# A running maximum in PSUM, a second add on GpSimd and no ones at the start, in a two-layer cross-attention kernel

## Chip, cores and metric

The kernel runs on the 8 cores of one Trainium2 chip, one item of the batch on each core, with no communication between them. The metric is the device time of the slowest core in microseconds.

## What is computed

Each core holds 56 query rows of 256 columns and 1500 context rows of 128 columns. The reference, cut to what the change touches:

```
# layer 0, cross-attention (16 heads of 128 columns)
q = rmsnorm(layernorm(x) @ Wq, gq)        # 56 rows
k = rmsnorm(ctx @ Wk, gk)                 # 1500 rows, every key divided by its root mean square
out0 = softmax(q @ k.T / sqrt(128)) @ (ctx @ Wv) @ Wo
x = x + out0
# layer 0, feed-forward with ternary weights; layer 1, cross-attention with a mask;
# layer 1, mixture of 8 experts (2 chosen) and shared experts
```

The keys' root mean square needs the sum of the squares of each key over its 128 columns: 1500 rows times 16 heads.

## The kernel before, in words

The context is cut into KT = 12 tiles of KP = 125 rows, taken in PAIRS = 6 pairs. The 16 heads of a layer go in NG = 4 units of HG = 4 heads, so a unit has QG = 224 columns (4 heads of 56 queries). Units 0 to 3 are layer 0, units 4 to 7 layer 1. Each engine has its own list of instructions, written out by hand; semaphores join them, and an engine executes its list strictly in order.

Keys are made in groups of 4 heads, LEAD = 2 groups ahead of the scores: groups 0 and 1 in a preamble, group 2 during unit 0, group 3 during unit 1. Group g has its tile pairs numbered j = 6g to 6g + 5. For each pair

- TensorE multiplies context by key weights (`keys`, line 550), each product as three half-precision ones of high and low parts,
- ScalarE squares the result from PSUM into SBUF (`square`, line 1008),
- GpSimd adds the upper 64 of each head's 128 squares to the lower 64, from pair 6 on (`key_half`, line 442),
- VectorE sums what is left, 128 columns a head for pairs 0 to 5 and 64 after that (`key_sum`, line 1339).

After the six pairs of a group VectorE makes the variance (`key_var`, line 1345), ScalarE a logarithm, an exponential and a square (`key_r0`), and VectorE two small steps that make the reciprocal root exact (`key_newton`, lines 1350 and 1351). The square goes to a place in a PSUM bank, `key_correction(g)`.

In a unit, step p of six: TensorE multiplies queries by context for two tiles (`scores`, line 594) into one of two PSUM banks; VectorE scales them with the keys' reciprocal roots into SBUF (`score`, line 1368), sums the squares of a pair of group u + 2, and takes the running maximum over the tiles (`max_step`, lines 1387 to 1393). The first maximum, at p = 1, has two tiles of scores as its inputs, the later ones the running maximum and one tile; at p = 5 it goes in halves and ends in the tile `macc` in SBUF. The place of the running maximum is `macc` in units 0 and 1 and a PSUM bank from unit 2 on (`running_max`, line 296). TensorE transposes `macc` (`max_T`), VectorE reduces it (`max_column`, line 1397), TensorE spreads it (`max_spread`) and VectorE and GpSimd subtract it from the scores in the next unit (line 1405 and line 435). ScalarE takes the exponentials (line 1019) and TensorE the weighted averages of the context (line 625), one unit behind the scores.

The orders that matter around the change:

- VectorE in unit 0, step p: score, sum of pair 10 + p at p = 0 and 1, the variance of group 1 at p = 1, sum of pair 11 + p from p = 1 on, maximum; at p = 1 then three steps on the second half of the queries, at p = 3 the low half of the last group of key weights (`wk_low(3)`, line 1470) and of the folded queries, at p = 4 `key_newton(1)`. Behind p = 5 stand the sum of pair 17 and the variance of group 2. Unit 1 begins with its score of p = 0, the two steps on the mask (lines 1512 and 1514) and the score of p = 1.
- GpSimd: the low halves of query and folded weights (line 415) and the adds of pairs 6 to 11 in the preamble, the adds of pairs 12 to 17 in unit 0, those of pairs 18 to 23 with two subtractions in unit 1, then the low halves of many weights.
- ScalarE doesn't begin the squares of pair j before VectorE has summed pair j - 3, since three buffers are shared (`squares`).
- TensorE begins with `warm_up(7, ...)`, seven products of a 128x128 tile of ones that nobody reads (line 530), then transposes the normalised x (line 525), does seven more and begins the keys of group 0.
- The loads are issued by SyncE in one row at the start; ScalarE makes the high halves of the weights as they land (lines 977, 981 and 1190), between its squares.

Of the kernel before, what the change touches and what calls it, by code (L numbers as in the profile page):

```python
# [12 lines left out]
ALU = mybir.AluOpType  # L13
# [9 lines left out]
H, HD, KV1 = 16, 128, 8  # L23
KP, KT = 125, 12
KK = DM // 128
HG = 4
NG = H // HG
QG = HG * T
PAIRS = KT // 2
LEAD = 2  # L30
# [33 lines left out]
def build(nc, x, xtg, ctxn, ctxt, mask, wq0, wk0, wkt0, wv0, wo0, fct, pjt,  # L64
          wq1, wkt1, wvt1, wo1, gu, wd, wd_tail, out):
    with ExitStack() as st:
        def sb(name, shape, dt=F32):
            return st.enter_context(nc.sbuf_tensor(name, shape, dt))

        def sem(name):  # L70
            return st.enter_context(nc.semaphore(name))
# [61 lines left out]
        def wd_block(l, n, k):  # L133

            part = next(i for i, (n0, n1, _) in enumerate(WD_PARTS) if n0 <= n < n1)
            c = (n - WD_PARTS[part][0]) * DM + k * 128
            return wd16[part][l][:, c:c + 128]
# [8 lines left out]
        def squares(j):  # L146

            if j < LEAD * PAIRS:
                flat = S[:, :, :, :].rearrange("p b t q -> p (b t q)")
                s = SQ_EARLY - 1 - j % SQ_EARLY  # L150
            else:
                flat, s = (sq_region[0:KP], sq_region[0:KP], q_region[0:KP, 2 * H * T:])[j % SQ_LATE], (0, 1, 0)[j % SQ_LATE]
            return flat[:, s * 2 * HG * HD:(s + 1) * 2 * HG * HD].rearrange("p (t n) -> p t n", t=2)

        ktmp = sb("ktmp", [KP, KT, HG])
        ssq = sb("ssq", [KP, NG, KT, HG])
        krstd = sb("krstd", [KP, NG, KT, HG])
        macc = sb("macc", [KP, 2 * QG])
# [49 lines left out]
        KEY_BANKS = ((0, 1, 2, 3), (0, 1))  # L208
# [7 lines left out]
        PV_BANKS, MAX_BANK, O_BANK = (4, 5), 6, 7  # L216
# [10 lines left out]
        def bank(i):  # L227
            return banks[:, i, :]
# [12 lines left out]
        idz, consts, v_chain, g_chain, low_piece = [sem(n) for n in ("idz", "consts", "v_chain", "g_chain", "low_piece")]  # L241
# [15 lines left out]
        k_ps, k_sq, k_half, k_red, k_var, k_ln, k_r0, k_rstd = [sem(n) for n in (  # L257
            "k_ps", "k_sq", "k_half", "k_red", "k_var", "k_ln", "k_r0", "k_rstd")]
# [30 lines left out]
            else:  # L289
                eng.wait_ge(sub_v, sub_count(u, c, False))  # L290

        MACC_BANK = KEY_BANKS[1][1]

        def running_max(u):

            return bank(MACC_BANK)[0:KP, 0:2 * QG] if u >= NG - LEAD else macc[:, :]

        AW = CD + 1
        averages = banks[0:2 * T, PV_BANKS[0]:PV_BANKS[1] + 1, 0:AW]
# [15 lines left out]
        heads_half = [bank(O_BANK)[:, 0:HQ], bank(0)[:, 0:HQ]]  # L315

        HALF_ROOT = 0.5 ** 0.5
        KEY_NEWTON_BANKS = PV_BANKS[1], PV_BANKS[0], O_BANK, KEY_BANKS[1][0]

        def key_correction(g):  # L320

            return bank(KEY_NEWTON_BANKS[g])[0:KP, 0:KT * HG].rearrange("p (t h) -> p t h", h=HG)

        def half_sem(sems, u, j):
# [16 lines left out]
        def part_cols(i, n0, n1):  # L341

            return slice((n0 - MOE_PARTS[i][0]) * T, (n1 - MOE_PARTS[i][0]) * T)
# [3 lines left out]
        def flat_chunks(t, n0, n1):  # L347
            return t[:, n0:n1, :].rearrange("p n t -> p (n t)")
# [48 lines left out]
        def _(pool):  # L397
# [9 lines left out]
            pieces = [0]  # L407
# [30 lines left out]
            def key_half(j):  # L438

                pool.wait_ge(k_sq, 2 * j + 2)  # L440
                sq = squares(j).rearrange("p t (h d) -> p (t h) d", d=HD)
                pool.tensor_tensor(sq[:, :, 0:HD // 2], sq[:, :, 0:HD // 2], sq[:, :, HD // 2:], ALU.add).then_inc(k_half, 1)  # L442

            def gu_low(w, k):
                pool.wait_ge(gu_hi, KK * w + k + 1)
# [27 lines left out]
            for j in range(PAIRS, (LEAD + 1) * PAIRS):  # L473
                if j == PAIRS + 2:
                    wkT0_lower(1)
                key_half(j)
            for p in range(PAIRS):
                if 0 <= p - 3 < NCH - NCH // 2:
                    subtract(0, p - 3 + NCH // 2)
                key_half((LEAD + 1) * PAIRS + p)  # L480
# [41 lines left out]
        def _(pe):  # L522
# [4 lines left out]
            def warm_up(n, b):  # L527

                for _ in range(n):
                    pe.matmul(bank(b)[:, 0:128], ones[:, :], ones[:, :], start=True, stop=True)  # L530

            def stream_T(n, ready):

                pe.wait_ge(xn_ready, ready)
                b = bank(MAX_BANK)
                for k in range(KK):
                    mm = transpose(b[:, k * T:(k + 1) * T], xn[:, k * 128:(k + 1) * 128])
                mm.then_inc(xnT_ps, 1)
# [285 lines left out]
                fold(0, i, bank(QUERY_BANKS[i]))  # L824

            pe.wait_ge(consts, 4)
            warm_up(7, PV_BANKS[0])

            stream_T(0, 1)
            warm_up(7, PV_BANKS[0])  # L830
            for i in range(KT):
                keys(i)
            queries(0, 0, bank(QUERY_BANKS[0]))
# [137 lines left out]
        def _(act):  # L971
# [23 lines left out]
            def key_r0(g):  # L995

                act.wait_ge(k_var, g + 1)
                act.activation(ktmp[:, :, :], ssq[:, g, :, :], ACT.Ln).then_inc(k_ln, 1)
                act.wait_ge(k_ln, g + 1)
                act.activation(krstd[:, g, :, :], ktmp[:, :, :], ACT.Exp, scale=-0.5).then_inc(k_r0, 1)  # L1000
                act.wait_ge(k_r0, 2 * g + 1)
                act.activation(key_correction(g), krstd[:, g, :, :], ACT.Square, scale=HALF_ROOT).then_inc(k_r0, 1)
# [50 lines left out]
            def evacuate(u, t):  # L1053

                n = (u - NG) * KT + t
                act.wait_ge(raw, u * PAIRS + t // 2 + 1)
                if t == 0 and u - 2 >= 0:
                    act.wait_ge(pv, u - 1)
                ring = RAW_BANKS[1]
                src = bank(ring[n // 2 % len(ring)])[0:KP, t % 2 * QG:(t % 2 + 1) * QG]  # L1060
                if t in (2, 3):
                    act.wait_ge(mstep, PAIRS * u)
                    act.activation(running_max(u)[:, (t - 2) * QG:(t - 1) * QG], src, ACT.Identity, bias=mbias[:, t:t + 1],
                                   scale=float(HD) ** -0.5)
                act.activation(S[:, u % 2, t, :], src, ACT.Identity, bias=mbias[:, t:t + 1],  # L1065
                               scale=float(HD) ** -0.5).then_inc(score1, 1)
# [230 lines left out]
        def _(dve):  # L1297
# [32 lines left out]
            def key_sum(j):  # L1330

                g, p = divmod(j, PAIRS)
                sq = squares(j).rearrange("p t (h d) -> p (t h) d", d=HD)
                if j < PAIRS:
                    dve.wait_ge(k_sq, 2 * j + 2)
                else:
                    dve.wait_ge(k_half, j - PAIRS + 1)
                    sq = sq[:, :, 0:HD // 2]
                dve.tensor_reduce(ssq[:, g, 2 * p:2 * p + 2, :].rearrange("p t h -> p (t h)"), sq,  # L1339
                                  AX.X, ALU.add).then_inc(k_red, 1)  # L1340

# [11 lines left out]
            def key_newton(g):  # L1353
                dve.wait_ge(k_r0, 2 * g + 2)
                newton(krstd[:, g, :, :], ssq[:, g, :, :], key_correction(g), k_rstd)
# [17 lines left out]
            def max_step(u, p):  # L1373

                if u < NG:
                    dve.wait_ge(score0, u * PAIRS + p + 1)
                else:
                    dve.wait_ge(score1, (u - NG) * KT + 2 * p + 2)
                if p > 1:
                    dve.wait_ge(mstep, PAIRS * u + p - 1)  # L1380
                else:
                    wait(dve, maccT, u)
                s, r = S[:, u % 2, :, :].rearrange("p (r t) q -> p r (t q)", t=2), running_max(u)
                if p < PAIRS - 1:
                    if u == NG - LEAD and p == 1:
                        dve.wait_ge(k_sq, NG * KT)
                    dve.tensor_tensor(r, s[:, 0, :] if p == 1 and u < NG else r, s[:, p if p > 1 or u < NG else 0, :],  # L1387
                                      ALU.max).then_inc(mstep, 1)
                    return
                dve.tensor_tensor(macc[:, 0:QG], r[:, 0:QG], s[:, p, 0:QG], ALU.max)  # L1390
                dve.tensor_tensor(r[:, QG:], r[:, QG:], s[:, p, QG:], ALU.max).then_inc(mstep, 1)
                dve.wait_ge(mstep, PAIRS * u + p)
                dve.tensor_tensor(macc[:, 0:QG], r[:, QG:], macc[:, 0:QG], ALU.max).then_inc(mstep, 1)
# [122 lines left out]
            def step(u):  # L1516
                l, g = divmod(u, NG)
                late = 2 - l if g == 1 else 0
                for p in range(PAIRS):
# [10 lines left out]
                    if u == 0 and p < 2:  # L1530
                        key_sum(LEAD * PAIRS - 2 + p)
                    if u == 0 and p == 1:
                        key_var(1)
                    if l == 0 and g + LEAD < NG and p > 0:
                        key_sum((g + LEAD) * PAIRS + p - 1)
# [19 lines left out]
                if l == 0 and g + LEAD < NG:  # L1555
                    key_sum((g + LEAD) * PAIRS + PAIRS - 1)
                    key_var(g + LEAD)
# [174 lines left out]
            for n0, n1, rows in by_rows(*MOE_PARTS[0]):  # L1732
                ins = dve.tensor_tensor(flat_chunks(hid, n0, n1)[0:rows], flat_chunks(sil, n0, n1)[0:rows],
                                        bank(UP_BANKS[0])[0:rows, part_cols(0, n0, n1)], ALU.mult)
# [74 lines left out]
```

## Time and profile before

| | us |
|---|---|
| three timed runs: median (lowest to highest) | 216.49 (212.06 to 216.59) |
| the profiled execution: time | 211.11 |
| its slowest core (core 1): span | 209.4 |
| its other cores: spans | 205.5 to 209.0 |

The profile is of one execution, on its slowest core; the time of that execution is 1.7 us longer than the span, for what lies around the first and last instruction. It gives the busy time of each engine, the chain of waits that ended last, and the costliest groups of instructions by line. From the same trace come timelines of an engine, and tables by stretches of time. PE is TensorE, DVE is VectorE, ACT is ScalarE, POOL is GpSimd.

### The profile page before, as it was taken

The numbers are of one execution on the slowest core, as the hardware profiler recorded it, in microseconds if no ns is written. First come the engines' busy times: TensorE is split into PE (matmuls) and PEld (weight loads), VectorE is DVE, ScalarE is ACT, GpSimd is POOL, SyncE is SP. The second block draws the span as 40 slices with busy tenths as digits, with TensorE's granted clock in tenths as the row PEclk, the third lists the DMA queues.
The fourth block names the chain that finished last, engine by engine and source line by source line (L and its number), as shares of the span: only waits on it lengthen the run. The fifth ranks groups of instructions, "written<-read, shape, count | busy, mean of one in ns | idle before, by whom it ended". The sixth has DMA issues, their size and how long they took to land.

```text
span 209.4 us, 4668 instructions; the slowest of 8 cores (205.5 to 209.4 us)
## 1 busy us (share of the span) xinstructions
PE 176.6 (84%) x1869; PEld 143.7 (69%) x1869; DVE 148.6 (71%) x290; ACT 141.2 (67%) x264; POOL 118.0 (56%) x108
## 2 busy tenths in 40 slices
PE   6788699977789968889977895987699998989894
PEld 6554376754466868789766444877588897878793
DVE  2548797899969799797985885335775667673463
ACT  2697999775357597798752784175798989672161
POOL 2045689746468299487999310897008759347100
PEclk9999699999999999999999997896999999999999
DMA  4999898995000770000000000799400000000000
GB/s 97 327 296 264 242 287 263 331 321 203 5 0 2 219 282 3 3 0 0 3 2 2 3 0 0 244 302 312 180 0 3 0 3 0 0 6 0 0 6 14
DMA packets 6062, 22.13 MB, mean 106 GB/s; under 512 B 768, under 2 KB 2968, under 8 KB 5016
## 3 DMA queue, kind: packets, MB, share of 16 engines
q1 hardware_dynamic: 6040, 21.83, 33.8%
q8 instruction: 15, 0.25, 0.5%
q14 instruction: 7, 0.06, 0.1%
HBM read 21.77 MB, written 0.06 MB: 104 GB/s over the span
## 4 chain that ended last, share of the span: by engine, by line
PE 28%; DVE 27%; ACT 14%; POOL 12%; issue 8%; DMA 6%; SPq 3%; POOLq 0%; DVEq 0%; ACTq 0%
DMA wq_sb<-wq 6%; PE banks L625 5%; PE banks L550 5%; POOL wq_sb L415 5%; PE banks L594 5%; ACT S L1019 4%; DVE S L1368 4%; DVE S L1405 4%; DVE banks L1387 3%; PE banks L525 3%; ACT S L1065 3%; DVE macc L1387 3%; DVE ssq L1339 2%; PE banks L530 2%; POOL ff_region L415 2%
## 5 line engine op out<-in xcount | busy, mean ns | idle before, releaser
L625 PE MATMUL banks<-ctxN,S 125*112 125x129 f32 x384 | 52.1, 278 | 5.4 <-ACT S L1019 5.1
L625 PEld LDWEIGHTS banks<-ctxN,S 125*112 125x112 f32 x384 | 45.3, 176 | 9.2 <-ACT S L1019 7.0
L594 PE MATMUL banks<-qk,ctxT 128*125 128x224 f16 x288 | 36.0, 266 | 8.2 <-DVE S L1368 6.0
L550 PE MATMUL banks<-key_region,ctxT 128*125 128x512 f16 x144 | 35.7, 386 | 2.7 <-DVE ctxT L1594 1.4
L594 PEld LDWEIGHTS banks<-qk,ctxT 128*125 128x125 f16 x288 | 29.9, 139 | 9.7 <-DVE S L1368 8.6
L415 POOL TENSOR_TENSOR key_region<-key_region,gu_hi_sb 128x440 f16<-128x440 f32 (+1 forms) x20 | 21.2, 1065 | 19.5 <-ACT gu_hi_sb L989 15.5
L1019 ACT ACTIVATE S<-S 125x672 f32<-125x672 f32 x32 | 24.0, 764 | 8.4 <-DVE S L1405 7.9
L550 PEld LDWEIGHTS banks<-key_region,ctxT 128*125 128x125 f16 x144 | 18.8, 138 | 13.3 <-issue 2.6
L1405 DVE TENSOR_TENSOR S<-S,banks 125x672 f32<-125x672 f32 x26 | 21.8, 846 | 2.8 <-ACT msp L1014 1.6
L415 POOL TENSOR_TENSOR wq_sb<-wq_sb,wq_hi 128x512 f16<-128x512 f32 x14 | 17.8, 1280 | 10.5 <-ACT wq_hi L981 10.0
L1065 ACT ACTIVATE S<-banks,mbias 125x224 f32<-125x224 f32 x48 | 19.1, 452 | 3.9 <-PE banks L594 3.6
L530 PE MATMUL banks<-ones 128*128 128x128 f32 x114 | 18.4, 310 | 1.8 <-POOL ctxN L404 1.8
L530 PEld LDWEIGHTS banks<-ones 128*128 128x128 f32 x114 | 16.6, 221 | 3.1 <-POOL ctxN L404 1.8
L1387 DVE TENSOR_TENSOR banks<-banks,S 125x448 f32<-125x448 f32 x22 | 13.9, 631 | 4.4 <-ACT S L1065 4.1
L442 POOL TENSOR_TENSOR sq_region<-sq_region 125x512 f32<-125x512 f32 x8 | 11.2, 1402 | 8.4 <-ACT sq_region L1008 8.3
L415 POOL TENSOR_TENSOR vo_region<-vo_region,gu_hi_sb 128x512 f16<-128x512 f32 x12 | 14.5, 1224 | 2.4 <-ACT vo_region L1028 2.0
L1368 DVE TENSOR_TENSOR S<-banks,krstd 125x448 f32<-125x448 f32 x24 | 14.7, 614 | 1.3 <-PE banks L594 1.3
L1008 ACT ACTIVATE S<-banks 125x512 f32<-125x512 f32 x24 | 13.3, 604 | 0.4 <-PE banks L550 0.2
L435 POOL TENSOR_TENSOR S<-S,msp 125x672 f32<-125x672 f32 x6 | 9.6, 1616 | 6.7 <-ACT msp L1014 6.7
L425 POOL TENSOR_TENSOR lnr<-lnv,mhalf 56x1 f32<-56x1 f32 x5 | 2.7, 545 | 18.7 <-DVE lnv L1313 11.6
L1008 ACT ACTIVATE sq_region<-banks 125x512 f32<-125x512 f32 x16 | 9.2, 594 | 5.1 <-PE banks L550 4.9
L1339 DVE TENSOR_REDUCE ssq<-S 125x8 f32<-125x1024 f32 (+1 forms) x12 | 11.3, 945 | 1.8 <-ACT S L1008 1.8
(202 smaller groups left out, 358.3 us busy)
## 6 DMA issues: line engine op xcount, KB each, us to landing
wq_sb<-wq SPq DMA_DIRECT2D x8, 512.0 KB, 16.0
key_region<-gu SPq DMA_DIRECT2D x2, 1760.0 KB, 17.1
vo_region<-wo SPq DMA_DIRECT2D x1, 2048.0 KB, 16.6
key_region<-wo SPq DMA_DIRECT2D x1, 2048.0 KB, 12.4
ff_region<-wd SPq DMA_DIRECT2D x1, 1664.0 KB, 8.3
key_region<-wk SPq DMA_DIRECT2D x4, 256.0 KB, 11.5
key_region<-wkt SPq DMA_DIRECT2D x2, 512.0 KB, 12.5
vo_region<-wv SPq DMA_DIRECT2D x1, 1024.0 KB, 18.3
```

Of the source, the lines that this page charges most:

```text
L415: ins = pool.tensor_tensor(out[:, c], whole[:, c], high[:, c], ALU.subtract)
L530: pe.matmul(bank(b)[:, 0:128], ones[:, :], ones[:, :], start=True, stop=True)
L550: mm = pe.matmul(b[0:KP, :], ctxT16[:, lc, t * KP:(t + 1) * KP], wk16[:, lw, g * HG * HD:(g + 1) * HG * HD], start=(n == 0), stop=(n == 2))
L594: mm = pe.matmul(b[0:KP, j * QG:(j + 1) * QG], ctxT16[:, lc, t * KP:(t + 1) * KP], qk16[:, lq, c], start=(n == 0), stop=(n == 2))
L625: mm = pe.matmul(averages[:, j, :], S[:, u % 2, t, j * 2 * T:(j + 1) * 2 * T], ctxN[:, t, :], start=(t == 0), stop=(t == KT - 1))
L1008: act.activation(squares(j)[:, i % 2, :], key_bank(i)[0][0:KP, :], ACT.Square).then_inc(k_sq, 1)
L1019: act.activation(s, s, ACT.Exp).then_inc(exp, 1)
L1065: act.activation(S[:, u % 2, t, :], src, ACT.Identity, bias=mbias[:, t:t + 1], scale=float(HD) ** -0.5).then_inc(score1, 1)
L1339: dve.tensor_reduce(ssq[:, g, 2 * p:2 * p + 2, :].rearrange("p t h -> p (t h)"), sq, AX.X, ALU.add).then_inc(k_red, 1)
L1368: dve.tensor_tensor(S[:, u % 2, 2 * p:2 * p + 2, :].rearrange("p t (h q) -> p (t h) q", q=T), bank(ring[n % len(ring)])[0:KP, 0:2 * QG].re ...
L1387: dve.tensor_tensor(r, s[:, 0, :] if p == 1 and u < NG else r, s[:, p if p > 1 or u < NG else 0, :], ALU.max).then_inc(mstep, 1)
L1405: dve.tensor_tensor(s, s, bank(MAX_BANK)[0:KP, 0:QG].unsqueeze(1).broadcast_to([KP, CT, QG]), ALU.subtract).then_inc(sub_v, 1)
```

## The change

Four edits:

1. In units 0 and 1 the running maximum lies in PSUM: in bank MAX_BANK (6) in unit 0, in bank O_BANK (7) in unit 1. Only the output and one input of `max_step` change place; the first maximum of a unit still reads two tiles of scores from SBUF, and the last one still ends in `macc`.
2. Bank 7 held the key correction of group 2, which is used in unit 1. That one goes to the tile `ktmp` in SBUF.
3. For pairs 12 to 17 (the keys of group 2, made in unit 0) GpSimd adds twice: 64 columns on 64, then 32 on 32, the second waiting for the first. VectorE's sum then reads 32 columns a head in place of 64.
4. Both `warm_up(7, ...)` of the preamble are gone.

```diff
+        def quartered(j):
+
+            return LEAD * PAIRS <= j < (LEAD + 1) * PAIRS

-        MACC_BANK = KEY_BANKS[1][1]
+        MACC_BANK, MAX_BANKS0 = KEY_BANKS[1][1], (MAX_BANK, O_BANK)

         def running_max(u):

-            return bank(MACC_BANK)[0:KP, 0:2 * QG] if u >= NG - LEAD else macc[:, :]
+            return bank(MAX_BANKS0[u] if u < LEAD else MACC_BANK)[0:KP, 0:2 * QG]

-        KEY_NEWTON_BANKS = PV_BANKS[1], PV_BANKS[0], O_BANK, KEY_BANKS[1][0]
+        KEY_NEWTON_BANKS = PV_BANKS[1], PV_BANKS[0], None, KEY_BANKS[1][0]

         def key_correction(g):

+            if KEY_NEWTON_BANKS[g] is None:
+                return ktmp[:, :, :]
             return bank(KEY_NEWTON_BANKS[g])[0:KP, 0:KT * HG].rearrange("p (t h) -> p t h", h=HG)

# GpSimd, key_half(j)
-                pool.tensor_tensor(sq[:, :, 0:HD // 2], sq[:, :, 0:HD // 2], sq[:, :, HD // 2:], ALU.add).then_inc(k_half, 1)
+                ins = pool.tensor_tensor(sq[:, :, 0:HD // 2], sq[:, :, 0:HD // 2], sq[:, :, HD // 2:], ALU.add)
+                if quartered(j):
+                    pieces[0] += 1
+                    ins.then_inc(low_piece, 1)
+                    pool.wait_ge(low_piece, pieces[0])
+                    ins = pool.tensor_tensor(sq[:, :, 0:HD // 4], sq[:, :, 0:HD // 4], sq[:, :, HD // 4:HD // 2], ALU.add)
+                ins.then_inc(k_half, 1)

# TensorE, start
             pe.wait_ge(consts, 4)
-            warm_up(7, PV_BANKS[0])

             stream_T(0, 1)
-            warm_up(7, PV_BANKS[0])

# VectorE, key_sum(j)
-                    sq = sq[:, :, 0:HD // 2]
+                    sq = sq[:, :, 0:HD // 4 if quartered(j) else HD // 2]
```

## Rows read from the trace of the kernel before

**Rows 1.** Chain of waits of core 1: start us, us, what

```profile
...
40.75 1.63 DVE macc L1387
...
61.54 1.15 DVE macc L1387
...
63.49 0.77 ACT S L1019
...
```

**Rows 2.** Busy us of the engines (instructions), clock, DMA, core 1, unit 0

```profile
core 1: us, PE busy (x) PEld busy (x) DVE busy (x) ACT busy (x) POOL busy (x), PEclk, DMA share, GB/s
36.00:54.30 18.30, 15.13 (x93) 10.38 (x93) 16.84 (x29) 11.79 (x23) 11.24 (x9) 1.00 0.76 255
...
```

**Rows 3.** Timelines: first score and unit 1's spread of core 2, first score of core 7

```profile
37.12 0.62 DVE L1368 TENSOR_TENSOR S<-banks,krstd 125x448 f32<-125x448 f32 x1 [0.64 <-PE banks L594]
...
72.39 0.37 PE L525 MATMUL banks<-ident,mcol 112*125 112x112 f32 x2
...
36.29 0.62 DVE L1368 TENSOR_TENSOR S<-banks,krstd 125x448 f32<-125x448 f32 x1 [0.63 <-PE banks L594]
```

**Rows 4.** VectorE's groups by form: busy us, mean ns of one, idle before

```profile
L1387 DVE TENSOR_TENSOR banks<-banks,S 125x448 f32<-125x448 f32 x22 | 13.9, 631 | 4.4 <-ACT S L1065 4.1
L1339 DVE TENSOR_REDUCE ssq<-S 125x8 f32<-125x1024 f32 x6 | 7.2, 1213 | 1.8 <-ACT S L1008 1.8
...
L1387 DVE TENSOR_TENSOR macc<-macc,S 125x448 f32<-125x448 f32 x6 | 5.9, 976 | 0.0
L1339 DVE TENSOR_REDUCE ssq<-sq_region 125x8 f32<-125x512 f32 x8 | 5.4, 674 | 0.0
...
L1387 DVE TENSOR_TENSOR banks<-S 125x448 f32<-125x448 f32 x2 | 3.3, 1657 | 0.1
...
L1390 DVE TENSOR_TENSOR macc<-banks,S 125x224 f32<-125x224 f32 x6 | 2.3, 391 | 1.3 <-ACT S L1065 1.0
...
```

**Rows 5.** VectorE's timeline, core 1: start us, us, instruction

```profile
26.01 1.03 DVE L1345 TENSOR_SCALAR ssq<-ssq 125x48 f32<-125x48 f32 x1
...
40.67 1.71 DVE L1387 TENSOR_TENSOR macc<-S 125x448 f32<-125x448 f32 x1
...
49.82 1.42 DVE L1387 TENSOR_TENSOR macc<-macc,S 125x448 f32<-125x448 f32 x1
...
52.65 1.02 DVE L1390 TENSOR_TENSOR macc<-macc,S 125x224 f32<-125x224 f32 x1
...
55.02 0.19 DVE L1345 TENSOR_SCALAR ssq<-ssq 125x48 f32<-125x48 f32 x1
...
```

**Rows 6.** GpSimd's timeline, core 1, with the idle time before an instruction

```profile
25.84 1.16 POOL L415 TENSOR_TENSOR wq_sb<-wq_sb,wq_hi 128x512 f16<-128x512 f32 x1
...
38.76 1.27 POOL L442 TENSOR_TENSOR sq_region<-sq_region 125x512 f32<-125x512 f32 x1 [0.86 <-ACT sq_region L1008]
40.63 1.27 POOL L442 TENSOR_TENSOR sq_region<-sq_region 125x512 f32<-125x512 f32 x1 [0.60 <-ACT sq_region L1008]
...
56.24 1.27 POOL L442 TENSOR_TENSOR sq_region<-sq_region 125x512 f32<-125x512 f32 x1 [2.82 <-ACT sq_region L1008]
...
```

**Rows 7.** GpSimd's groups by form: busy us, mean ns of one, idle before

```profile
L415 POOL TENSOR_TENSOR ff_region<-ff_region,wq_hi 128x512 f16<-128x512 f32 x3 | 3.5, 1157 | 3.5 <-ACT wq_hi L993 3.3
...
L415 POOL TENSOR_TENSOR ff_region<-ff_region,wq_hi 96x256 f16<-96x256 f32 x1 | 0.7, 673 | 0.0
...
```

**Rows 8.** TensorE's timelines: ones on core 1, first keys on cores 2 and 7

```profile
1.83 3.36 PE L530 MATMUL banks<-ones 128*128 128x128 f32 x14 [1.83 <-POOL ctxN L404]
...
5.50 2.00 PE L530 MATMUL banks<-ones 128*128 128x128 f32 x14
...
10.31 3.94 PE L550 MATMUL banks<-key_region,ctxT 128*125 128x512 f16 x11 [2.62 <-DVE ctxT L1594]
...
10.05 4.29 PE L550 MATMUL banks<-key_region,ctxT 128*125 128x512 f16 x19 [1.75 <-DVE ctxT L1594]
...
```

**Rows 9.** Busy us and granted clock (PEclk), core 2, 10 to 12 us

```profile
10.00:12.00 2.00, 1.69 (x4) 0.98 (x5) 1.47 (x4) 1.17 (x4) 0.00 (x0) 0.50 0.92 310
```

**Rows 10.** Waits of ScalarE, core 7, 8 to 30 us: us, times, longest

```profile
ACT wq_hi L981 <- DMA wq_sb<-wq: 0.3, 1, 0.3
```

## The prediction

> **What bounds the kernel now.** I read the spans of the cores first, then the chain of waits of the slowest core, then the stretches it names, engine by engine. In units 0 and 1 the chain hardly leaves VectorE, which goes from scores to sums of squares to running maxima; two of the maxima's pieces in it are 1.63 and 1.15 us long. At 63.49 us it goes over to ScalarE's exponentials [rows 1] and stays with those and TensorE's averages to the end of unit 1. Over 36.0 to 54.3 us, unit 0, VectorE is busy 16.84 of 18.30 us, TensorE 15.13, ScalarE 11.79, GpSimd 11.24 [rows 2]. A microsecond of VectorE is a microsecond of the kernel there. From the first score to the spread of unit 1's maximum core 2 takes 72.39 - 37.12 = 35.27 us [rows 3]; the other cores run through the same order of work, so what is gained there is gained on each. What follows (units 2 and 3, whose copies on ScalarE set off GpSimd's long row of low halves) starts from unit 1's end, and the weights it needs are loaded by then: I let the difference pass through one to one.
>
> **Running maximum in PSUM.** The maximum over 125x448 has a mean of 0.976 us with its running operand in SBUF and 0.631 in PSUM [rows 4]. The memory's speed isn't the reason. The slow ones lie over an add of GpSimd: one begins at 40.67 and ends at 42.38 [rows 5], the add begins at 40.63 and ends at 41.90 [rows 6]; VectorE stands until that is over and needs 0.48 more. With one input in PSUM it doesn't: 22 of them have the mean of 0.631 in stretches where GpSimd works too, while the two whose inputs both lie in SBUF took 1.657 [rows 4]. Step by step, on the path:
> - unit 0, step four: 1.42 to 0.63, -0.79; the half operation of step five: 1.02 to 0.39, -0.63 [rows 4, 5]. Sum -1.4.
> - unit 1, step two: 1.15 [rows 1] to 0.63, -0.5. Its later steps lie behind 63.49 us, where the chain has left VectorE: nothing.
> - the first step of each unit keeps both inputs in SBUF: nothing.
>
> Together -1.9 us. Bounds: -1.4 (unit 0 alone) and -2.7 (all six of 0.976, 6 x 0.345 = 2.1, and the half one). The two or three hundredths by which a quiet PSUM one is slower are inside the rounding.
>
> **GpSimd adds twice.** VectorE's sum costs 1.213 us over 1024 columns and 0.674 over 512 [rows 4]; over 256 that makes 0.674 - 0.27 = 0.41, so six save 1.6 us. GpSimd pays for it. The trace has no add of this form over 256 columns; its nearest two-input rows are 0.673 (256) and 1.157 (512) [rows 7], so I take 1.27 - 0.48 = 0.79. Bounds: 0.67 (that row itself) and 1.27 (no cheaper than the first add). With a short gap, since the second waits for the first, a pair of tiles takes GpSimd 1.27 + 0.79 + 0.04 = 2.1 us. Pairs have come every 1.87 us, with GpSimd idle 0.60 us before the next [rows 6]: that slack goes and it falls behind. Followed through unit 0 in the times of before:
> - pair 12 is ready at 38.76 + 2.1 = 40.9 instead of 40.03. Its sum ends at 41.35; the first maximum meets the add of pair 13 (now from 40.9 to 42.2) and ends at 42.65 against 42.38: +0.3.
> - pairs 13 to 16 are ready at 43.4, 45.5, 48.8 and 50.9, about when VectorE comes to them: four sums, -1.1. Pair 15's second add stands behind VectorE's low half of the fourth key weight, which has two inputs in SBUF.
> - pair 17 is ready at 53.0. With the maxima faster VectorE is there at 52.3: +0.7, less 0.3 for the shorter sum.
> - GpSimd, late, goes straight on with unit 1's pairs 18 and 19 (52.9 to 54.2 and 54.3 to 55.5), where it was idle for 2.82 us before 56.24 [rows 6]. The small steps behind the sums now meet it: the variance (0.19 us at 55.02) and after it the mask's bias. That small ones stand too is seen at 26.01, where the variance took 1.03 [rows 5] over a GpSimd piece of 25.84 to 27.00 [rows 6]. Price 0.6 and 0.8 us; unit 1's second score is queued on VectorE behind both, and TensorE's scores behind that.
>
> Sum: 0.3 - 1.1 + 0.7 - 0.3 + 1.4 = +1.0 us. Bounds: -1.1 (never late, nothing stands) and +3.5 (second add as long as the first: 6 x 0.48 = 2.9 more on GpSimd, of which waits for ScalarE's squares take back 0.4).
>
> The Trainium skill (Perfetto Trace Analysis, Optimizing Scalar/DVE Operations) says that moving work between VectorE and GpSimd might not help, since the two share a read port. The rows agree on the stall; they give the sign here only through GpSimd's slack.
>
> **No ones in the preamble.** The 14 records of ones ahead of the first transposes take 3.36 us, the 14 behind them 2.00 [rows 8]: the first ran at the lower clock. Nothing waits for either: the keys begin after 2.62 and 1.75 us of idle time, released by VectorE's low half of the context [rows 8]. So leaving them out gives nothing. What they leave behind is TensorE at 2.4 GHz, and without them the first keys run at 1.2. Core 2 shows that case: granted clock 0.50 over 10 to 12 us [rows 9], keys from 10.31 [rows 8], first score at 37.12 [rows 3], 26.81 later; core 7, whose clock didn't fall, needed 36.29 - 10.05 = 26.24 [rows 3, 8]. That is 0.6 at most. The cover is ScalarE, which makes the weights' high halves between the squares and waits for their loads itself, 0.3 us on core 7 [rows 10]. I take +0.1. Bounds: 0, and +1.3 without cover (the two keys ahead of ScalarE's first long job: 4.29 us for 19 records, three a key, is 0.65 us a key, doubled at half clock).
>
> **Key correction of group 2 in SBUF.** Two steps of 0.2 us late in unit 1 have both inputs in SBUF now. I take +0.1; bounds 0 and +1.7 (both standing as at 26.01, 0.84 each).
>
> **The sum.** -1.9 + 1.0 + 0.1 + 0.1 = -0.7 us. The profiled execution (span 209.4, time 211.11) would go to 210.4. The timed runs lie above it, at 212.06, 216.49 and 216.59; on their median the same difference gives 216.49 - 0.7 = 215.8 us, which I name. A run like the lowest would give 211.4, and the range takes that in.
>
> **The rivals.**
> - *GpSimd keeps up.* The second add costs 0.67, the small steps don't meet it, and of its -1.1 half is on the path: -1.9 - 0.5 + 0.2 = -2.2, 214.3 us. For it: GpSimd is idle 7.06 of unit 0's 18.30 us [rows 2], and six second adds need some 5. Against it: the idle time lies in pieces such as the 0.60 and the 2.82 [rows 6], and the order on GpSimd is fixed.
> - *GpSimd becomes the bound of unit 0* (the other side). Place: the sums of pairs 12 to 17. With a second add of 1.27 a pair takes 2.6 us; six from 38.76 end at 54.4, and the part becomes its upper bound: -1.9 + 3.5 + 0.2 = +1.8, 218.3 us. In between the price is about linear, 2.5 us over 0.48: from a second add of 0.92 us on the kernel is slower.
> - *The first keys' half clock isn't covered.* +1.3 in place of +0.1: +0.5, 217.0 us. For it: core 7's 0.3 us of slack [rows 10]. Against it: core 2. The Trainium skill (TensorE: Matmul & The Clock Gate, Part 1: The HAM clock gate) has the throttled clock as the default, which activity lifts. The slow first fourteen agree; by that rule every core begins its keys slow.
>
> **How the numbers follow.** Forecast 0.52, GpSimd keeps up 0.18, GpSimd the bound 0.17, clock 0.13. No case reaches 2% (4.3 us), which is about what a measurement of this kernel can tell from no change. Within 2%: 0.89. For a gain over 2% I leave 0.06 and for a loss 0.05, since the runs shown spread by as much themselves. The forecast's own range on the median is 215.2 to 216.4. The whole one goes from 210.0 (the lowest run, 212.06, less 2.1) to 217.3 (past the clock's case, into the lower half of GpSimd's).
>
> **What would show it.** Right: maxima of units 0 and 1 at 0.63 but for the first of each; six sums at 0.41; GpSimd with hardly any idle time from 38.8 to 55 us; the last sum of unit 0 waiting for GpSimd; a variance or mask step of 0.5 to 1 us behind it; first score to unit 1's spread 34.4 us in place of 35.27. Wrong: a second add far from 0.79, small steps that stay at 0.2, first scores more than 0.5 us late on most cores, or the difference at unit 1's end not found at the end.

## The result, and the profile after

The changed kernel takes 217.44 us (median of four runs, 216.81 to 218.07) beside 214.28 us for the kernel before (four runs, 211.26 to 216.59); the ratio is 1.0295, interval 1.021 to 1.039: slower. That ratio leaves out runs in which one die stands behind the other, two of the four on either side, and for the kernel before those are its two longest, so that the medians of all runs differ by less, 1.5%. The lowered clock described here lies on both dies of the changed kernel in all four of its runs, so it is in the ratio and in the medians.

The spans of the cores come first, as they did before the change:

```profile
core: us from the first to the last instruction, mean granted TensorE clock
core 0: 216.0 us, clock 0.856
core 1: 212.1 us, clock 0.853
core 2: 208.9 us, clock 0.925
core 3: 209.0 us, clock 0.937
core 4: 213.4 us, clock 0.855
core 5: 213.5 us, clock 0.850
core 6: 210.6 us, clock 0.930
core 7: 210.7 us, clock 0.917
```

In the execution before, every core had a mean clock of 0.967 or more and a span of 205.5 to 209.4 us. Now all eight are lower, two by two. The page's row of the granted clock over 40 slices, core 0, shows a step that the page before did not have; the busy times in stretches of cores 0 and 2 give its level:

```profile
PEclk9998778888888888888888888888888889999999
```

```profile
core 0: us, PE busy (x) PEld busy (x) DVE busy (x) ACT busy (x) POOL busy (x), PEclk, DMA share, GB/s
17.00:25.00 8.00, 5.10 (x59) 2.98 (x60) 5.82 (x6) 5.99 (x11) 4.95 (x4) 0.81 0.96 263
100.00:120.00 20.00, 18.90 (x191) 16.09 (x188) 14.59 (x30) 10.86 (x18) 19.13 (x14) 0.81 0.01 2
180.00:200.00 20.00, 18.25 (x194) 16.44 (x193) 12.67 (x27) 13.56 (x25) 12.63 (x13) 1.00 0.01 2
...
core 2: us, PE busy (x) PEld busy (x) DVE busy (x) ACT busy (x) POOL busy (x), PEclk, DMA share, GB/s
5.00:16.00 11.00, 8.08 (x26) 4.61 (x26) 5.00 (x7) 7.85 (x13) 2.31 (x2) 1.00 0.99 268
17.00:25.00 8.00, 6.32 (x89) 3.86 (x88) 6.30 (x8) 7.92 (x14) 4.99 (x5) 1.00 1.07 347
...
180.00:200.00 20.00, 19.47 (x254) 18.09 (x253) 10.37 (x33) 7.42 (x13) 8.64 (x9) 0.81 0.01 2
```

The granted clock is 0.81 of 2.4 GHz, neither of the two levels that the prediction reckoned with. Cores 0 and 1 have it from about 17 to 177 us, cores 4 and 5 from 20 to 179, cores 2 and 3 and cores 6 and 7 from 140 to 142 us to the end. Edits 1 to 3 touch nothing ahead of 36 us, so an onset at 17 to 20 us points to edit 4, the ones.

Units 0 and 1 on core 2, whose clock was full there, answer to [rows 3 to 6] (timelines of TensorE, VectorE and GpSimd):

```profile
7.99 4.50 PE L562 MATMUL banks<-key_region,ctxT 128*125 128x512 f16 x10 [2.92 <-DVE ctxT L1604]
...
36.47 0.62 DVE L1378 TENSOR_TENSOR S<-banks,krstd 125x448 f32<-125x448 f32 x1 [0.63 <-PE banks L606]
...
40.55 0.42 DVE L1349 TENSOR_REDUCE ssq<-sq_region 125x8 f32<-125x256 f32 x1 [0.77 <-POOL sq_region L453]
40.89 1.34 DVE L1397 TENSOR_TENSOR banks<-S 125x448 f32<-125x448 f32 x1
...
44.86 0.62 DVE L1397 TENSOR_TENSOR banks<-banks,S 125x448 f32<-125x448 f32 x1
...
52.24 0.42 DVE L1349 TENSOR_REDUCE ssq<-gu_hi_sb 125x8 f32<-125x256 f32 x1 [0.53 <-POOL gu_hi_sb L453]
52.70 0.78 DVE L1355 TENSOR_SCALAR ssq<-ssq 125x48 f32<-125x48 f32 x1
...
53.93 0.93 DVE L1522 CAST mask_f<-mask_u 125x12 f32<-125x12 uint8 x1
...
65.17 0.35 DVE L1360 TENSOR_TENSOR ktmp<-ktmp,ssq 125x48 f32<-125x48 f32 x1
...
70.72 0.37 PE L537 MATMUL banks<-ident,mcol 112*125 112x112 f32 x2
...
39.79 0.73 POOL L453 TENSOR_TENSOR sq_region<-sq_region 125x256 f32<-125x256 f32 x1
...
41.82 0.99 POOL L453 TENSOR_TENSOR sq_region<-sq_region 125x256 f32<-125x256 f32 x1
...
51.47 0.73 POOL L453 TENSOR_TENSOR gu_hi_sb<-gu_hi_sb 125x256 f32<-125x256 f32 x1
52.16 2.66 POOL L448 TENSOR_TENSOR sq_region<-sq_region 125x512 f32<-125x512 f32 x2
```

Nearly every row that the prediction named is there. The running maximum takes 0.62, the sums 0.42; VectorE waits for GpSimd at pair 12 (0.77) and pair 17 (0.53); GpSimd still stands idle once, for 0.89 us, ahead of pair 15; the variance (0.78) and the mask step (0.93) lie over GpSimd's adds from 52.16. From the first score to unit 1's spread it is 70.72 - 36.47 = 34.25 us, 1.02 less than the 35.27 of [rows 3]; 34.4 was predicted. On cores 0, 1, 4 and 5, at 0.81, the same stretch takes 36.18 us. So the gain was made and a loss of several microseconds lay on top of it.

The first row of that fence shows the other part of edit 4, keys that begin at the lower clock: ten key matmuls in 4.50 us, where core 7 before needed 4.29 for 19 [rows 8].

### The profile page after: what moved, and what is told of

The parts are those of the page before. It is cut to its first block, busy times and chain, and to the rows that moved or that the text cites. A ratio compares the mean times of both kernels' runs of the same rounds, so it can differ in the third digit from the quotient of the medians.

```text
span 216.0 us, 4619 instructions; the slowest of 8 cores (208.9 to 216.0 us)
## 1 busy us (share of the span) xinstructions
PE 189.5 (88%) x1841; PEld 154.3 (71%) x1841; DVE 145.4 (67%) x290; ACT 142.0 (66%) x264; POOL 121.6 (56%) x114
## 4 chain that ended last, share of the span: by engine, by line
PE 47%; DVE 20%; ACT 14%; issue 8%; POOL 6%; DMA 2%; SPq 0%; POOLq 0%; DVEq 0%; ACTq 0%
PE banks L637 13%; PE banks L562 9%; PE banks L606 9%; PE banks L537 4%; ACT S L1029 4%; DVE banks L1397 3%; DVE S L1415 3%; DMA key_region<-ctxt 2%; PE banks L542 2%; ACT S L1075 2%; DVE ssq L1349 2%; POOL ff_region L421 2%; DVE ff_region L1500 2%; POOL sq_region L448 2%; PE banks L577 2%
## 5 line engine op out<-in xcount | busy, mean ns | idle before, releaser
L637 PE MATMUL banks<-ctxN,S 125*112 125x129 f32 x384 | 58.5, 303 | 3.9 <-ACT S L1029 3.8
L637 PEld LDWEIGHTS banks<-ctxN,S 125*112 125x112 f32 x384 | 51.6, 198 | 7.6 <-ACT S L1029 5.4
L562 PE MATMUL banks<-key_region,ctxT 128*125 128x512 f16 x144 | 43.0, 446 | 4.4 <-DVE ctxT L1604 3.5
L606 PE MATMUL banks<-qk,ctxT 128*125 128x224 f16 x288 | 39.9, 287 | 4.7 <-DVE S L1378 2.4
L606 PEld LDWEIGHTS banks<-qk,ctxT 128*125 128x125 f16 x288 | 33.9, 154 | 8.4 <-DVE S L1378 4.6
L562 PEld LDWEIGHTS banks<-key_region,ctxT 128*125 128x125 f16 x144 | 21.8, 160 | 17.8 <-issue 7.1
L421 POOL TENSOR_TENSOR wq_sb<-wq_sb,wq_hi 128x512 f16<-128x512 f32 x14 | 16.7, 1202 | 12.3 <-ACT wq_hi L991 11.8
L1397 DVE TENSOR_TENSOR banks<-banks,S 125x448 f32<-125x448 f32 x28 | 17.6, 630 | 5.7 <-ACT S L1075 5.4
L542 PE MATMUL banks<-ones 128*128 128x128 f32 x86 | 13.7, 302 | 0.0
L542 PEld LDWEIGHTS banks<-ones 128*128 128x128 f32 x86 | 12.3, 213 | 1.4 <-issue 1.2
```

What stands on the lines that cost most here:

```text
L421: ins = pool.tensor_tensor(out[:, c], whole[:, c], high[:, c], ALU.subtract)
L562: mm = pe.matmul(b[0:KP, :], ctxT16[:, lc, t * KP:(t + 1) * KP], wk16[:, lw, g * HG * HD:(g + 1) * HG * HD], start=(n == 0), stop=(n == 2))
L606: mm = pe.matmul(b[0:KP, j * QG:(j + 1) * QG], ctxT16[:, lc, t * KP:(t + 1) * KP], qk16[:, lq, c], start=(n == 0), stop=(n == 2))
L637: mm = pe.matmul(averages[:, j, :], S[:, u % 2, t, j * 2 * T:(j + 1) * 2 * T], ctxN[:, t, :], start=(t == 0), stop=(t == KT - 1))
```

## The experiments

In these, a pair is cores 0 and 1, 2 and 3, 4 and 5, or 6 and 7 of one run; it counts as lowered when the mean of its two clocks is under 0.95 (both cores always fell together). All runs of a kernel are counted in pairs and medians; the ratio is formed as in the result, and blank where there is none. A record is one matmul of the trace; a call `warm_up(7, ...)` leaves 14. Each set of four ran on one chip, with the kernel before beside it.

| set | kernel | records of ones | lowered pairs | median us | ratio to before [interval] |
|---|---|---|---|---|---|
| A | before | 28 | 17 of 88 | 214.83 | |
| A | ones back (edits 1 to 3) | 28 | 7 of 48 | 213.11 | 0.985 [0.978, 0.993] |
| A | no ones alone (edit 4) | 0 | 18 of 28 | 216.37 | 1.013 [1.006, 1.019] |
| A | edits 1 and 2 alone | 28 | 6 of 24 | 213.14 | 0.986 [0.979, 0.994] |
| A | edit 3 alone | 28 | 11 of 52 | 215.64 | 0.994 [0.988, 1.001] |
| B | before | 28 | 12 of 92 | 214.25 | |
| B | first group alone | 14 | 8 of 52 | 213.29 | 0.995 [0.991, 1.000] |
| B | second group alone | 14 | 4 of 28 | 214.68 | 0.989 [0.980, 0.999] |
| B | second group doubled | 42 | 7 of 48 | 215.93 | 1.000 [0.994, 1.005] |
| B | weights for ones | 14 | 10 of 32 | 216.69 | |
| C | before | 28 | 7 of 68 | 213.28 | |
| C | two records | 2 | 18 of 28 | 215.46 | 1.020 [1.003, 1.037] |
| C | changed again | 0 | 17 of 48 | 215.60 | 1.008 [0.999, 1.017] |
| C | two adds for 13 to 16, edits 1 and 2 | 28 | 3 of 32 | 209.73 | 0.984 [0.976, 0.992] |
| C | six records | 6 | 10 of 24 | 215.82 | |
| D | before | 28 | 17 of 44 | 216.51 | |
| D | changed again | 0 | 16 of 24 | 216.75 | 1.017 [1.008, 1.026] |
| D | first group alone | 14 | 17 of 28 | 216.30 | 1.009 [0.996, 1.022] |
| D | second group alone | 14 | 17 of 28 | 215.44 | 1.012 [1.000, 1.024] |
| D | weights for ones | 14 | 21 of 32 | 217.16 | |

The changed kernel in the result itself: 0 records, 15 of 16 pairs.

### Set A: which edit

The theory was that leaving the ones out brings the lowered clock; the rival, that the denser units 0 and 1 do.

```diff
             pe.wait_ge(consts, 4)
+            warm_up(7, PV_BANKS[0])
 ...
             stream_T(0, 1)
+            warm_up(7, PV_BANKS[0])
```

> The changed kernel with both groups of ones put back (edits 1 to 3 alone). Theory: leaving the ones out is what lowers the granted clock to 0.81 in long stretches from 17 us on. Then the mean clocks here are back at 0.96 to 1.00 as before the change, units 0 and 1 still take 34.2 us from first score to unit 1's spread at full clock (35.27 before), and the time is 0.994 to 1.000 of before. Rival: the denser units 0 and 1 (edits 1 to 3) bring the lower clock. Then the clocks stay at 0.85 to 0.93 and the ratio at about 1.03.

The second kernel is the one before with those two calls removed:

> The kernel before without its ones in the preamble (edit 4 alone). Theory: ratio 1.03 to 1.04 with stretches of clock 0.81 that begin before unit 0 on some cores and mean clocks of 0.85 to 0.93. Rival (edits 1 to 3 bring the lower clock): ratio 0.998 to 1.005, clocks 0.96 to 1.00, first scores at most 0.6 us later.

The third has edits 1 and 2 with the ones kept (`quartered` of the changed kernel returns False):

> Edits 1 and 2 alone: running maximum in PSUM, key correction in SBUF, one add on GpSimd, ones kept. By the predicted steps units 0 and 1 take 35.27 - 1.9 = 33.3 us and the ratio is 0.991. If GpSimd's second add cost nothing in the change, 34.2 us as in the changed kernel.

The fourth has edit 3 alone with the ones kept (`running_max` and `KEY_NEWTON_BANKS` as before):

> Edit 3 alone: GpSimd adds twice for pairs 12 to 17, running maximum in SBUF, ones kept. By the predicted steps GpSimd is late and VectorE's maxima in SBUF meet it more often: units 0 and 1 take 36.3 to 37.7 us in place of 35.27, ratio 1.005 to 1.012. If the shorter sums were a gain by themselves, 33.7 to 35.0 us.

The theory held and the rival fell: with the ones back the kernel is faster than before, with nothing but the ones gone it is slower, and its lowered pairs go from about 2 in 10 to 6 in 10. Its size was missed: 1.013 in place of 1.03 to 1.04, with 18 of 28 pairs lowered where the result had 15 of 16; and with the ones back the ratio, 0.985, lies below the 0.994 to 1.000 expected. What 0.81 costs is seen in one execution of the second kernel, where core 0 has it and core 4 has not: first a stretch in which each executes 166 matmuls, not all of them the same ones, then 18 weighted averages, the same on either core:

```profile
core 0: us, PE busy (x) PEld busy (x) DVE busy (x) ACT busy (x) POOL busy (x), PEclk, DMA share, GB/s
100.00:120.00 20.00, 18.91 (x166) 14.71 (x163) 14.47 (x31) 10.60 (x20) 17.21 (x13) 0.81 0.01 2
...
core 4: us, PE busy (x) PEld busy (x) DVE busy (x) ACT busy (x) POOL busy (x), PEclk, DMA share, GB/s
100.00:120.00 20.00, 16.89 (x166) 12.94 (x165) 14.06 (x31) 12.64 (x23) 18.85 (x14) 1.00 0.01 2
...
68.28 2.65 PE L625 MATMUL banks<-ctxN,S 125*112 125x129 f32 x18 [0.54 <-ACT S L1017]
...
70.91 2.25 PE L625 MATMUL banks<-ctxN,S 125*112 125x129 f32 x18 [0.68 <-ACT S L1017]
```

TensorE is busy 18.91 us in the first case and 16.89 in the second; the 18 averages take 2.65 us at 0.81 and 2.25 at full clock, 18% more. Over a whole run the price shows in the runs of before in this set: 212.78 us (median of 9 without a lowered pair) against 216.61 (13 with one), 3.8 us. In the other three sets the same difference is 1.6, 4.2 and 4.2 us.

Units 0 and 1, at full clock: 34.25 us with edits 1 to 3, 33.36 with edits 1 and 2 (33.35 to 33.37 on the eight cores), 35.67 with edit 3 alone, 35.26 with edit 4 alone. Edit 3 alone missed both of its ranges, 36.3 to 37.7 us and a ratio of 1.005 to 1.012. The third kernel shows what the second add costs by not having it (core 2):

```profile
37.45 0.63 DVE L1380 TENSOR_TENSOR S<-banks,krstd 125x448 f32<-125x448 f32 x1 [0.64 <-PE banks L606]
...
41.33 1.72 DVE L1399 TENSOR_TENSOR banks<-S 125x448 f32<-125x448 f32 x1
...
53.42 0.68 DVE L1351 TENSOR_REDUCE ssq<-gu_hi_sb 125x8 f32<-125x512 f32 x1
54.13 0.19 DVE L1357 TENSOR_SCALAR ssq<-ssq 125x48 f32<-125x48 f32 x1
...
54.79 0.16 DVE L1524 CAST mask_f<-mask_u 125x12 f32<-125x12 uint8 x1
...
70.82 0.37 PE L537 MATMUL banks<-ident,mcol 112*125 112x112 f32 x2
```

No wait ahead of the last sum, a variance of 0.19 and a mask step of 0.16. With edit 3 alone (core 2) these three are just as quick, and the maxima in SBUF stand instead:

```profile
55.44 1.34 DVE L1405 TENSOR_TENSOR macc<-macc 125x224 f32<-125x224 f32 x1
...
56.70 0.41 DVE L1351 TENSOR_REDUCE ssq<-gu_hi_sb 125x8 f32<-125x256 f32 x1
57.14 0.19 DVE L1357 TENSOR_SCALAR ssq<-ssq 125x48 f32<-125x48 f32 x1
```

### Set B: what of the ones

All four are the changed kernel with ones put back in part. First the call ahead of `stream_T` alone, then the one behind it alone:

> The changed kernel with the first group of ones (14 matmul records ahead of the first transposes) put back, the second left out. Theory A, what matters is that TensorE is at 2.4 GHz when the keys begin: the first group raises the clock at about 5 us, but some 3 to 4 us of idle time follow, in which it falls again on part of the cores; so a share of pairs of cores with a lowered mean clock between that of the kernel with both groups (0.15) and that of the changed one (0.94), about 0.4 to 0.6, and a ratio to the kernel before of 1.00 to 1.02. Theory B, the amount of work ahead of the keys counts, wherever it lies: about 0.4 to 0.6 as well, ratio 1.00 to 1.02. Theory C, that TensorE has run at all in the first microseconds is enough: share at most 0.25, ratio 0.98 to 0.99.

> The changed kernel with the second group of ones (14 records behind the first transposes, right ahead of the keys) put back, the first left out. The group now runs at the lower clock and takes some 3.4 us instead of 2.0, from about 5.2 to 8.6 us. Theory A (2.4 GHz when the keys begin): most cores have it by then, so the share of lowered pairs is at most 0.3 and the ratio 0.98 to 0.99, as with both groups. Theory B (amount of work): 0.4 to 0.6, ratio 1.00 to 1.02, the same as with the first group alone. If the share stays above 0.8, neither: then the first group does it.

Both calls, the second with 14 in place of 7:

> The changed kernel with both groups put back and the second doubled to 28 records, so that hardly any idle time is left ahead of the keys. The extra 14 records end at about 9.5 us at the latest: on the earliest cores the keys start up to 1 us later, on the others not. Theories A and B: the share of lowered pairs falls below that of the kernel with both groups (0.15), to 0.1 or less, ratio 0.975 to 0.985. Rival D, the ones do nothing beyond what the kernel with both groups shows: 0.1 to 0.3, ratio 0.983 to 0.995, the late keys included.

And key weights in place of the second group:

```diff
             stream_T(0, 1)
+            pe.wait_ge(ld_wk[0], 16)
+            for _ in range(7):
+                pe.matmul(bank(PV_BANKS[0])[:, 0:128], key_region[:, 0:128], key_region[:, 0:128], start=True, stop=True)
```

> As the kernel with the second group of ones alone, but the 14 records multiply a 128x128 piece of the key weights by itself instead of ones by ones: the same number of records and columns, with data as various as the keys' own. They start once that load has landed, at about 6.0 us, and end at about 9.4, up to 0.8 us into the keys' start. Theory A (only the clock level counts): as with the second group of ones, within 0.15 of its share. Rival E (what helps is that the work is light, since equal numbers switch little): share above 0.8 and ratio 1.02 to 1.035, as the changed kernel.

With the first group alone the keys of core 2 began as slowly as without ones, nine records in 4.07 us after 2.78 us of idle time:

```profile
1.84 3.36 PE L542 MATMUL banks<-ones 128*128 128x128 f32 x14 [1.84 <-POOL ctxN L410]
...
8.37 4.07 PE L562 MATMUL banks<-key_region,ctxT 128*125 128x512 f16 x9 [2.78 <-DVE ctxT L1605]
```

Yet only 8 of 52 pairs were lowered. So theories A (2.4 GHz when the keys begin) and B (the amount of work), which expected 0.4 to 0.6 there, fell, and C, any work at all, looked right. More ones gave nothing (7 of 48; that kernel's ratio is above all that was expected of it, which is not accounted for), and weights stood in between.

### Set C: how much, the same again, and a better version

Theory C was put to kernels with fewer ones ahead of `stream_T`, `warm_up(1, ...)` and `warm_up(3, ...)`, beside the changed kernel unaltered:

> The changed kernel with a single call of ones (2 records instead of 14) ahead of the first transposes and none behind them. The keys still begin at the lower clock. Theory C, that TensorE has run at all in the first microseconds is enough: share of pairs of cores with a lowered mean clock as with the whole first group, at most 0.25, ratio 0.985 to 1.00. Theory B, an amount of work is wanted: share 0.5 or more, ratio 1.01 to 1.03.

> The changed kernel with three calls of ones (6 records) ahead of the first transposes and none behind them. Theory C: share of lowered pairs at most 0.25, the same as with 2 or 14 records. Theory B: between those of 2 and of 14 records, about 0.3 to 0.6.

> The changed kernel once more, on the same chip as the other three. If its lowered clock goes with the missing ones and not with the chip or the hour, its share of lowered pairs is 0.6 or more and its ratio to the kernel before 1.015 to 1.035; if it went with the chip or the hour, the share is near 0.2 and the ratio near 1.00.

Theory C fell: 18 of 28 with two records, 10 of 24 with six. Nor does the share fall with the number of ones on this chip, since with none it was 17 of 48. The changed kernel again had more lowered pairs than before (17 of 48 against 7 of 68), but far fewer than the 15 of 16 of the result, and its share and its ratio of 1.008 lie between the two outcomes that had been laid down. In two of its runs no pair was lowered; they took 211.73 and 213.13 us, the ten such runs of before 212.22 (median). So far as two runs tell, nothing is left of the change where the clock holds, and the loss is the clock's.

The fourth is the version that the account of unit 0 asks for: the ones, edits 1 and 2, and the second add where nothing waits for GpSimd.

```diff
-            return LEAD * PAIRS <= j < (LEAD + 1) * PAIRS
+            return LEAD * PAIRS + 1 <= j < LEAD * PAIRS + 5
```

> The maximum in PSUM, both groups of ones, and the second add for the pairs 13 to 16 alone. By the account of unit 0 pair by pair, pairs 12 and 17 are the ones that wait for GpSimd, and the variance and the mask step stand because GpSimd is late behind pair 17; the other four sums only gain. So the stretch from the first score to unit 1's spread goes from the 33.36 us of the maximum alone to 33.36 - 4 x 0.27 = 32.3 us, ratio about 0.980. Rival: GpSimd is late behind pair 16 as well, the variance stands (0.6), and it ends at 32.9 or above; if the second add hurts wherever it is, 33.4 or more.

It took 32.61 to 32.63 us for units 0 and 1 on all eight cores, 0.74 less than edits 1 and 2 alone, and its runs without a lowered pair have the median 208.95 us (five) against 212.22 for before (ten). Core 2, VectorE, the spread on TensorE, and GpSimd:

```profile
35.78 0.63 DVE L1380 TENSOR_TENSOR S<-banks,krstd 125x448 f32<-125x448 f32 x1 [0.64 <-PE banks L606]
...
39.65 1.72 DVE L1399 TENSOR_TENSOR banks<-S 125x448 f32<-125x448 f32 x1
...
45.91 0.77 DVE L1482 SCALAR_TENSOR_TENSOR key_region<-key_region 128x512 f16<-128x512 f32 x1
...
50.76 0.68 DVE L1351 TENSOR_REDUCE ssq<-gu_hi_sb 125x8 f32<-125x512 f32 x1
51.47 0.43 DVE L1357 TENSOR_SCALAR ssq<-ssq 125x48 f32<-125x48 f32 x1
...
68.39 0.37 PE L537 MATMUL banks<-ident,mcol 112*125 112x112 f32 x2
...
50.59 1.27 POOL L448 TENSOR_TENSOR sq_region<-sq_region 125x512 f32<-125x512 f32 x1
```

The last sum waits for nothing. The variance still lies over the add of 50.59 and stands 0.24, and the low half of the key weight takes 0.77, 0.09 more than without the second add: 33.36 - 4 x 0.27 + 0.24 + 0.09 = 32.61. The rival's mechanism is there at less than half its price. By its ratio this is the fastest of the kernels, though its interval overlaps those of the two of set A that keep the ones.

### Set D: the control that set B lacked

No kernel without ones had run on the chip of set B. So these ran together, with the edits of sets B and C:

> The changed kernel once more, to set the level on the chip of the next three. If missing ones bring the lowered clock on any chip, its share of lowered pairs is 0.3 or more; if that depends on the chip, it can be below 0.2, and then the runs with one group told nothing.

> The changed kernel with the first group alone (14 records). Theory B with 14 records as enough: share at most 0.2 and less than half of that without ones on this chip. Rival (that group does nothing, the chip did): as without ones, within 0.15.

> The changed kernel with the second group alone (14 records). Theory B with 14 as enough: as with the first group, at most 0.2; besides, the keys begin at the higher clock on most cores, so the first score comes some 0.9 us earlier than with the first group and the ratio is lower by 0.003 to 0.005. Rival (the chip did it): share as without ones.

> The 14 records behind the transposes with key weights in place of ones. If it matters that the data are ones (rival E): share as without ones. If only the work counts: at most 0.2, as with the second group of ones. The run before gave 10 of 32, between the two.

On this chip one group did nothing that the counts show: 17 of 28, 17 of 28 and 21 of 32, with 16 of 24 without ones. The reading of set B that 14 records are enough fell with that. The early first score did not come either: 37.07 us with the second group and 37.41 with the first (means of eight cores), 0.3 us apart and not 0.9. Before, with both groups, had 17 of 44, more than on the other chips and fewer than those four. Nine of its 11 runs had a lowered pair here, so its median is only 0.24 us below that without ones. Core 4 of the kernel with the first group:

```profile
20.00:30.00 10.00, 9.89 (x142) 6.81 (x139) 8.33 (x14) 9.87 (x21) 8.85 (x8) 0.81 1.08 364
100.00:120.00 20.00, 18.90 (x181) 14.93 (x177) 14.01 (x30) 10.54 (x20) 17.72 (x13) 0.81 0.01 2
180.00:200.00 20.00, 18.50 (x203) 16.68 (x202) 10.83 (x28) 9.68 (x18) 8.99 (x10) 1.00 0.01 2
```

## Why the prediction was wrong, step by step

**Running maximum in PSUM.** Right: -1.9 predicted, 33.36 - 35.27 = -1.91 measured, with edit 2 in it. Right in place too: on core 2 the time from the first score of unit 0 to that of unit 1 falls from 55.46 - 37.12 to 54.24 - 37.45 us, by 1.55 (-1.4 predicted), and the rest lies behind it (-0.5 predicted).

**GpSimd adds twice.** Right, in sum and in place: +1.0 predicted, 34.25 - 33.36 = +0.89 measured. The second add takes 0.73 (0.79 taken). Waits of 0.77 and 0.53, 0.59 more for the variance and 0.77 for the mask step make 2.66; six sums shorter by 0.27 give back 1.6, and the first maximum 0.38 (1.34 in place of 1.72): +0.7, with the low half's 0.09 +0.8. Neither rival on GpSimd came. Edit 3 alone cost only 0.40, less than expected of it. Its trace shows why: VectorE, held up by its slow maxima, comes to pair 17 when that is ready, and the variance and the mask step don't stand. The wait for pair 12 (0.77) and four pieces that stand longer than before (0.53, 0.53, 0.54 and 0.95) make 3.3; three that stand less (0.37, 0.33 and 0.64) and the shorter sums (1.6) give back 2.9.

**Key correction in SBUF.** Right in size: one of its two steps stood, 0.35 (the row at 65.17) in place of 0.20. Whether that lies on the path was not tried by itself.

**No ones in the preamble.** This is the step that failed, twice. As a term it was too small: "I take +0.1", covered by ScalarE. (Its upper bound counts 0.65 us a key, where 4.29 us for 19 records, three a key, is 0.68.) The first score, mean over the eight cores of a profile, came at 36.34, 36.24, 36.15, 36.57 and 36.18 us in the five kernels with both groups as before (the kernel before, sets A and C) and at 37.38, 37.07, 37.14 and 37.46 in the four without any: means of 36.30 and 37.26, +0.96 against bounds of 0 and 1.3. First scores more than 0.5 us late were one of the prediction's own signs of being wrong. On the cores that had full clock up to there the means are 36.25 (38 cores) and 37.01 (20), so about 0.8 is the slow keys and the rest goes with the 0.81. ScalarE's cover is there on such cores when their keys begin before 9.5 us: from the first key to the first score they take 27.4 us on the mean with ones and 27.5 without. It is not there when the keys begin later: 26.6 and 27.6. The prediction had read it from two cores of the later kind, 26.81 against 26.24. That alone would bring the sum to about nothing: the rival of the first keys' clock.

The larger failure is the sentence "What they leave behind is TensorE at 2.4 GHz": it took that for all they do. In the kernels without ones or with at most six records, 94 of 168 pairs were lowered (result, sets A, C and D); in those with both groups, before among them, 80 of 448. As the slowest core sets the time, one lowered pair is enough: 27 of the 29 runs without any ones had at least one, 40 of the 73 of before. The prediction may have had the price before it and taken it for noise: its runs of 212.06 and 216.49 differ by 4.4 us, where a lowered pair costs 1.6 to 4.2, but their clocks are not on record. The one profiled execution fell among those without.

The Trainium skill (TensorE: Matmul & The Clock Gate, Part 1) has a caution on a peak-current limiter that takes a die to 13/16 of the clock once three of its cores run dense matmuls. The level agrees, 0.81. Here it came by pairs of cores, with cores 0 and 1 at 0.81 and cores 2 and 3 of the same die at 1.00 until 140 us, and it ended at about 177 us with TensorE still busy 18.25 of 20 us. The page's rule would not have told a kernel with ones from one without; as a rival it would have named the level.

Open is why work ahead of the keys makes the lowered clock rarer, and why one group was followed by few lowered pairs in set B and by many in set D. The level without ones on the chip of set B was not measured, so whether 14 records helped there can't be said. Whether ones or weights matters isn't settled either.

## What to carry to other kernels

Where one kernel's runs differ by 2% among themselves, look up the clock and the span of every core of every run before calling it noise: an edit can change how often the dearer case comes, and then a term of that size belongs in the sum. Instructions on which nothing waits can still be worth their place, so try their removal alone, and on more than one chip. And when one engine relieves another, give it the pieces that nobody waits for: here the second add for four of six pairs gained 0.74 us, and for all six it lost 0.89.

## What the hardware showed that had not been expected

- A third granted level, 0.81, on both cores of a pair together. In the profiles of these kernels it begins at 14 to 20 us or at 137 to 142 us (once at 36), and where it begins early it is over at 174 to 180 us (197 in that one), with TensorE as busy as before. Each of these early stretches lasted 158 to 162 us, whenever it began; and while it ended on cores 0 and 1 of the changed kernel, cores 2 and 3 went on at 0.81 at the same time and as busy (19.47 of 20 us).
- The clock column is not to be relied on at the start of a run: core 2 of the changed kernel shows 1.00 over 5 to 16 us, while ten key matmuls take 4.50 us there and 19 take 4.29 on core 7 before.
- GpSimd's add is stretched by VectorE as VectorE is by it: 0.73 alone, 0.99 over the first maximum, 1.05 over the low half of the key weight.
